# Narrow local attention: the probabilities as the stationary operand, the division after the value product

## The diff under test

The value step swaps its operands: `pT` is stationary (64 rows, 32 columns) and the values move (64 columns), so the product comes out with queries on the partitions, in the part of the scores' banks where the scores were. ScalarE writes the exponentials straight into `prob`, undivided. VectorE's step `norm` is split: `total` sums and inverts, and `onorm` multiplies the value product by the inverse into a new buffer `os`. A new TensorE step `oturn` turns `os` with four transposes into a ring bank, from which ScalarE copies to `oT` as before. The bank of the old product goes to the ring, which has four now. `sums` has four buffers. The order of steps and the delays of all engines are new.

```diff
-    ORDER = [("side", 0), ("score", 0), ("value", 1), ("v", 1), ("out", 0), ("side", 1), ("v", 0), ("k", 0), ("q", 0),
-             ("tk", 0), ("score", 1), ("tq", 0), ("flip", 0), ("q", 1), ("side", 2), ("value", 0), ("tk", 1), ("k", 1),
-             ("tq", 1), ("flip", 1)]
-    SIDE = [(("fshift",), (0, 1)), (("fturn",), (0, 2)), (("gate", 0), (1, 0)), (("gate", 1), (1, 0)),
-            (("gate", 2), (1, 0)), (("up", 0), (1, 1)), (("layer",), (2, 1)), (("shift",), (2, 1)),
-            (("up", 1), (1, 2)), (("up", 2), (2, 2)), (("down",), (3, 2))]
+    ORDER = [("value", 1), ("q", 0), ("score", 0), ("tq", 0), ("side", 0), ("v", 1), ("oturn", 1), ("score", 1), ("tq",
+             1), ("side", 1), ("v", 0), ("k", 0), ("out", 0), ("flip", 0), ("tk", 0), ("side", 2), ("flip", 1), ("q", 1),
+             ("value", 0), ("tk", 1), ("k", 1), ("oturn", 0)]
+    BEHIND = {("value", 0): 0, ("value", 1): 1, ("oturn", 0): 0, ("oturn", 1): 1, ("out", 0): 1}
+    SIDE = [(("fshift",), (0, 2)), (("fturn",), (1, 0)), (("gate", 0), (1, 2)), (("gate", 1), (2, 0)), (("gate", 2), (1,
+            2)), (("up", 0), (2, 0)), (("layer",), (2, 1)), (("shift",), (0, 2)), (("up", 1), (2, 2)), (("up", 2), (2, 2)),
+            (("down",), (3, 1))]
...
-    LATER = {"exp": 2.38, "exp_gap": 0.2, "unflip": 0, "ocopy": 0, "xn": 4.13, "act_ring": 0.14, "copy": 0.61,
-             "square": 1.93, "ssq": 5.02, "rot": 2.19, "newton": 6.48, "max": 0.4, "norm": 5.85, "norm_gap": 1.48,
-             "unflip_dve": 0.71, "dve_ring": 0.56, "cos": 5.45, "add": 7.38, "kmul": 9.18, "rstd": 0}
-
-    RING = ("shift", "proj", "turn", "out", "fshift", "fturn", "gate", "up", "down")
+    LATER = {"exp": 4.19, "exp_gap": 0.28, "unflip": 2.79, "ocopy": 2.68, "xn": 1.44, "act_ring": 1.48, "copy": 1.29,
+             "square": 1.84, "ssq": 2.0, "rot": 1.12, "newton": 7.67, "max": -1.59, "total": 6.48, "onorm": -2.0,
+             "norm_gap": 8.54, "unflip_dve": 0.35, "dve_ring": -0.11, "cos": 4.73, "add": 6.17, "kmul": 12.99, "rstd": 5.5}
...
-        sums = r.sb("sums", [P, 2, GP])
+        SUMS = 4
+        sums = r.sb("sums", [P, SUMS, GP, 2])
+        os = r.sb("os", [P, 2, GP, 2 * DH])
...
-        n_ring = 3
+        n_ring = 4
...
-        o_ps = r.ps("o", [P, GP, P])
+        o_ps = both_ps[:, :, :, 0:GP * DH].rearrange("p s h (j d) -> p s h j d", j=GP)
...
+                                e.wait_ge(*flipped(it, key, 2))
+                                e.wait_ge(*totaled(it, key, 2))
                                 e.wait_ge(*maxed(it, key))
                             h, j = i // GP, i % GP
                             col = 2 * j + h
-                            a = e.activation(s_ps[:, s, h, j], s_ps[:, s, h, j], ACT.Exp, bias=nmx[:, s, col:col + 1],
-                                             scale=rn[:, tt, 2 * u, col:col + 1])
+                            a = e.activation(prob[:, s, j, h * KEYS:h * KEYS + KEYS], s_ps[:, s, h, j], ACT.Exp,
+                                             bias=nmx[:, s, col:col + 1], scale=rn[:, tt, 2 * u, col:col + 1])
...
-                        elif kind == "ocopy":
-                            tt, u = key = step[1:]
+                        elif kind == "oturn":
+                            _, tt, u = step
 
                             reader = ("out", (tt - 2) % TT)
                             e.wait_ge(*ring.written(it, reader, ago(step, reader, 1 if tt < 2 else 0)))
-                            e.wait_ge(*valued(it, key))
-                            e.activation(oT[:, tt % 2, GP * u:GP * u + GP, :], o_ps[:], ACT.Copy).then_inc(ocopied.sem, 1)
+                            e.wait_ge(*ring.written(it, step))
+                            e.activation(oT[:, tt % 2, GP * u:GP * u + GP, :], ring.at(step).rearrange("p (j q) -> p j q", j=GP),
+                                         ACT.Copy).then_inc(ring.empty_of(step), 1)
...
-                        elif kind == "norm":
+                        elif kind == "total":
+                            key = step[1:]
+                            total = sums[:, order_of(key) % SUMS]
+                            e.wait_ge(*exped(it, key))
+                            e.tensor_reduce(total, prob[:, parity(key)].rearrange("p j (h k) -> p j h k", h=2), AX.X,
+                                            ALU.add).then_inc(totaled.sem, 1)
+                            e.drain()
+                            e.reciprocal(total, total)
+                            e.drain()
+                        elif kind == "onorm":
                             key = step[1:]
                             s = parity(key)
-                            e.wait_ge(*flipped(it, key, 2))
-                            e.wait_ge(*exped(it, key))
-                            e.tensor_reduce(sums[:], s_ps[:, s], AX.X, ALU.add)
-                            e.drain()
-                            e.reciprocal(sums[:], sums[:])
-                            e.drain()
-                            e.tensor_tensor(prob[:, s].rearrange("p j (h k) -> p h j k", h=2), s_ps[:, s], spread(sums[:], 3, KEYS),
-                                            ALU.mult).then_inc(scaled.sem, 1)
+                            e.wait_ge(*oturned_for_buffer(it, key, step))
+                            e.wait_ge(*valued(it, key))
+                            e.tensor_tensor(os[:, s].rearrange("p j (h d) -> p h j d", h=2), o_ps[:, s],
+                                            spread(sums[:, order_of(key) % SUMS].rearrange("p j h -> p h j"), 3, DH),
+                                            ALU.mult).then_inc(onormed.sem, 1)
...
-                            e.wait_ge(*unflipped(it, key, 2))
+                            e.wait_ge(*onormed_for_bank(it, key, step))
...
-                            e.wait_ge(*scaled(it, key))
+                            e.wait_ge(*exped(it, key))
...
-                            e.wait_ge(*ocopied(it, key, 1))
                             e.wait_ge(*unflipped(it, key, unflipped.per * lag(step)))
                             e.sem_inc(passed, 1)
                             for j in range(GP):
@@ -1113,15 +1158,22 @@
                                             values = vb[half, par, h, GP * u + j]
                                         else:
                                             values = vmix[half, par, (0, 2, 1, 2)[i], GP * u + j]
-                                        a = e.matmul(o_ps[half, j, cols], values, pT[half, s, j, cols], start=True, stop=True)
+                                        a = e.matmul(o_ps[cols, s, h, j], pT[half, s, j, cols], values, start=True, stop=True)
                             a.then_inc(valued.sem, 1)
+                        elif kind == "oturn":
+                            key = step[1:]
+                            e.wait_ge(*onormed(it, key, onormed.per * (lag(step) - lag(("value",) + key))))
+                            for j in range(GP):
+                                a = e.transpose(bank[:, j * P:j * P + P], os[:, parity(key), j], g.ident[:])
+                            a.then_inc(full, 1)
                         elif kind == "out":
                             tt = step[1]
                             if tt == 0:
 
                                 e.wait_ge(wo_ready, (l + 1) * 16)
-                            done = ("ocopy", tt, last_u)
-                            e.wait_ge(*ocopied(it, done[1:], ocopied.per * ago(step, done)))
+                            for u in range(groups):
+                                turned = ("oturn", tt, u)
+                                e.wait_ge(*ring.read(it, turned, ago(step, turned)))
```

More of the change, by code:

```diff
@@ L379, in narrow_attention_net @@
     FEED = [("fshift",), ("fturn",)] + GATES + UPS + [("down",)]
-    ORDER = [("side", 0), ("score", 0), ("value", 1), ("v", 1), ("out", 0), ("side", 1), ("v", 0), ("k", 0), ("q", 0),
-             ("tk", 0), ("score", 1), ("tq", 0), ("flip", 0), ("q", 1), ("side", 2), ("value", 0), ("tk", 1), ("k", 1),
-             ("tq", 1), ("flip", 1)]
-    SIDE = [(("fshift",), (0, 1)), (("fturn",), (0, 2)), (("gate", 0), (1, 0)), (("gate", 1), (1, 0)),
-            (("gate", 2), (1, 0)), (("up", 0), (1, 1)), (("layer",), (2, 1)), (("shift",), (2, 1)),
-            (("up", 1), (1, 2)), (("up", 2), (2, 2)), (("down",), (3, 2))]
+    ORDER = [("value", 1), ("q", 0), ("score", 0), ("tq", 0), ("side", 0), ("v", 1), ("oturn", 1), ("score", 1), ("tq",
[5 more added lines that the diff above has]
+            (("down",), (3, 1))]
     def tile_steps(tt):
-        nxt, after, prev = (tt + 1) % TT, (tt + 2) % TT, (tt - 1) % TT
+        nxt, after = (tt + 1) % TT, (tt + 2) % TT
         side = [[s for s, at in SIDE if at == (tt, i)] for i in range(3)]
@@ L402, in tile_steps @@
             elif what == "out":
-                steps += [("out", prev)]
-            elif (what, i) == ("value", last_u):
-                steps += [("value", prev, i)]
+                steps += [("out", (tt - BEHIND[what, i]) % TT)]
```

(66 more changed lines are left out.)

## The program it belongs to

```python
for _ in range(6):                      # each layer; B = 8, n = 512, dim 128
    h = shift_tokens(x)                 # half of the channels moved by one token
    q, k, v = split(h @ Wqkv)           # 16 heads of 64
    q, k = rotary(l2norm(q) * qs), rotary(l2norm(k) * ks)
    # each window of 32 queries sees its own 32 keys and the 32 before them
    sim = einsum('bhwie,bhwje->bhwij', q, k2) * 8.0
    sim = where(mask, -max, sim)
    o = einsum('bhwij,bhwje->bhwie', softmax(sim), v2)
    x = x + o.reshape(b, n, 1024) @ Wo
    x = x + feed_forward(layer_norm(shift_tokens(x)))   # gated with gelu
```

## The kernel as it stood

| | before |
|---|---|
| median of 3 runs | 8194.67 us (8189.16 to 8206.83) |
| span of the profiled execution | 8199.6 us |
| PE busy in the whole span | 6649.1 us (81%) |
| DVE | 5510.6 us (67%) |
| ACT | 4960.4 us (60%) |
| POOL | 4324.4 us (53%) |

### One profiled run, no edit

How to read it: one execution, slowest core, us unless ns; L and a number is a source line. 1 busy time by engine, 2 the same in 40 slices (tenths; PEclk the granted TensorE clock), 3 DMA queues, 4 the chain that set the end, 5 groups by cost and what they waited for, 6 DMA issues and landing times. The chain is left out here.

```text
span 8199.6 us, 240739 instructions
## 1 busy us (share of the span) xinstructions
PE 6649.1 (81%) x91538; PEld 4687.3 (57%) x91538; DVE 5510.6 (67%) x11702; ACT 4960.4 (60%) x10684; POOL 4324.4 (53%) x3786
## 2 busy tenths in 40 slices
PE   5777999999999999999999499986888757743367
PEld 2334666666676666666666388884555423322245
DVE  6885777777677777777777377775767668844432
ACT  5545887888788787788788344445767655412022
POOL 5775666666566666666666245553444357722000
PEclk9888999999999999999999699998999878856578
DMA  3322112111112112111111200001010033232001
GB/s 130 128 98 61 47 45 58 44 45 54 48 47 55 48 44 58 46 46 52 50 47 45 77 5 6 6 6 38 21 30 21 19 132 140 102 118 78 22 0 31
DMA packets 344449, 440.57 MB, mean 54 GB/s; under 512 B 151976, under 2 KB 235648, under 8 KB 324416
## 3 DMA queue, kind: packets, MB, share of 16 engines
q1 hardware_dynamic: 335632, 405.19, 16.1%
q10 hardware_dynamic: 1584, 15.21, 0.5%
q0 software_dynamic: 6144, 5.25, 0.4%
HBM read 217.42 MB, written 42.14 MB: 32 GB/s over the span
## 5 line engine op out<-in xcount | busy, mean ns | idle before, releaser
L1059 PE MATMUL L0f_ring<-L0f_wqkv,L0f_hT 128*128 128x512 f32 x2324 | 1168.5, 609 | 29.6 <-ACT L0f_hT L843 14.2
L807 POOL TENSOR_TENSOR L0f_qr<-L0f_qs,L0f_table 128x512 f32<-128x512 f32 x776 | 991.0, 1277 | 366.7 <-ACT L0f_qs L848 256.1
L814 POOL TENSOR_TENSOR L0f_qr<-L0f_qr,L0f_m 128x512 f32<-128x512 f32 x776 | 986.1, 1271 | 163.8 <-issue 98.8
L878 ACT ACTIVATE L0f_scores<-L0f_scores,L0f_nmx,L0f_rn 128x64 f32<-128x64 f32 x3072 | 987.6, 404 | 121.4 <-DVE L0f_nmx L983 120.4
L1116 PEld LDWEIGHTS L0f_o<-L0f_pT,L0f_vmix 64*64 64x64 f32 x18480 | 758.6, 136 | 155.7 <-issue 132.9
L1116 PE MATMUL L0f_o<-L0f_pT,L0f_vmix 64*64 64x32 f32 x18480 | 800.5, 221 | 46.9 <-ACT L0f_pT L886 32.2
L821 POOL TENSOR_TENSOR L0f_qr<-L0f_qr,L0f_rn 128x512 f32<-128x512 f32 x388 | 396.6, 1043 | 717.3 <-DVE L0f_rn L975 716.1
L1116 PE MATMUL L0f_o<-L0f_pT,L0f_vb 64*64 64x32 f32 x6160 | 750.5, 220 | 0.2
L952 DVE TENSOR_TENSOR L0f_m<-L0f_ring,L0f_table 128x512 f32<-128x512 f32 x776 | 523.7, 685 | 146.3 <-ACT L0f_qs L848 139.6
L1116 PEld LDWEIGHTS L0f_o<-L0f_pT,L0f_vb 64*64 64x64 f32 x6160 | 604.3, 137 | 0.8 <-issue 0.5
L848 ACT ACTIVATE L0f_qs<-L0f_ring 128x512 f32<-128x512 f32 x776 | 473.8, 611 | 153.8 <-PE L0f_ring L1059 146.2
(11 more groups left out here) (534 smaller groups left out, 16800.8 us busy)
## 6 DMA issues: line engine op xcount, KB each, us to landing
L0f_vmix<-L0f_vb SPq DMA_DIRECT2D x768, 128.0 KB, 2.4
L0a_bc_all<-L0a_bc_rows SPq DMA_DIRECT2D x32, 2048.0 KB, 11.3
L2a_bc_all<-L2a_bc_rows SPq DMA_DIRECT2D x32, 2048.0 KB, 11.3
L0f_vmix<-L0f_vb SPq DMA_DIRECT2D x672, 64.0 KB, 2.0
L1f_vmix<-L1f_vb SPq DMA_DIRECT2D x96, 128.0 KB, 2.3
L0f_wqkv<-L_ffn_wqkv_dram SPq DMA_DIRECT2D x7, 1536.0 KB, 6.3
L2f_parts<-L2f_zero ACTq DMA_DIRECT2D x8, 1088.0 KB, 12.1
n_s<-mixer_out SPq DMA_DIRECT2D x32, 256.0 KB, 4.8
```

The lines of the kernel that those rows point to most:

```text
L807: e.tensor_tensor(rotated, qs[:, q % QN], spread(cos, 1, 8), ALU.mult).then_inc(cosed.sem, 1)
L814: e.tensor_tensor(rotated, rotated, m2[:, q % SN], ALU.add).then_inc(added.sem, 1)
L878: a = e.activation(s_ps[:, s, h, j], s_ps[:, s, h, j], ACT.Exp, bias=nmx[:, s, col:col + 1], scale=rn[:, tt, 2 * u, col:col + 1])
L1059: e.matmul(bank[:], hT[:, buffer_of(it, step), tt * P:tt * P + P], wqkv[:, layer % 2, col:col + 512], start=True, stop=True).then_inc(full, 1)
```

## Forecast, written ahead of the run

TensorE's sequence of steps, busy 2643 of 2900 us in the attention stage, sets the pace. Net 0.74 us times 384 groups gives 284 us, less 70 us for waits: 215 us gained, 7980 us, between 7880 and 8120.

## Measured

The edit saved 1.8% of the run time.

The changed kernel takes 8053.41 us (median of 4 runs, 8040.35 to 8056.22) against 8191.94 us before: the ratio is 0.9822, with a 95% interval of 0.9809 to 0.9836, so 138 us or 1.8% faster. The forecast was 7980 us, with a range of 7880 to 8120.

The account below looks back on a forecast made before the run.

Parts of the forecast that it names:

- The value step: TensorE's value step in the attention stage: takes the score step's 0.8 us instead of 1.99, 1.2 us less a group.
- "same": Outcome in which the kernel's time stays the same; chance 0.04, against 0.87 for faster and 0.09 for slower.
- The transposes: Four added transposes a group on TensorE, 0.46 us from start to start, like those of q.
- the sum of 284 us: TensorE's path in the attention stage: net 0.74 us less a group, times 384 groups.
- The term that was too small: Some waits grow with TensorE faster: 70 us taken back from the 284 us gain.
- ScalarE's rising share: ScalarE's busy share in the attention stage rises from 77% to about 82% as TensorE gets faster.
- "The other engines keep their loads": Sum's reduction (691 ns) and a 128x512 product remain; the copy to oT (623 ns) only reads another bank.
- "helps": A fourth ring bank helps where new transposes wait for the division and the scores' banks come free later; no size given.
- The slower side: The 64*32 tiles overlap no better, value step stays 1.99 us, transposes add 177 us: 8371 us; chance of slower 0.09.

## Afterwards

### Why the prediction was right, and where it was too high

The measured time, 8053 us, is faster by 138 us; 215 were forecast. The direction and the mechanism held; one term was too small. The gain is clear of noise (ratio 0.981 to 0.984) but under 2%, where a kernel counts as the same here, and the forecast had given "same" a chance of 0.04.

**The value step.** The forecast said that with the probabilities stationary the step would take the score step's 0.8 us instead of 1.99, because it has the score step's form: 64 rows by 32 columns of the array and 64 moving columns. It took 0.78 us, and the value step's matmuls are busy 337 us in the stage instead of 805. This is the main cause of the gain: by the kernel's slices the old form used two of the array's four 64x64 tiles, the new one all eight of its 64x32 tiles. The Trainium skill's page "TensorEngine Tiling (Array Packing)", section "Performance Considerations", names this move, a swap of the stationary and the streamed operand with column tiling where the streamed one is short (32 columns here). The trace agrees: 1.99 to 0.78 us.

**The transposes.** They were put at 0.46 us a group and take 0.46 to 0.53. So the sum of 284 us for TensorE was fair as work. Added up over 48 sequences from the start of each step to the start of the next, idle time left out, the value steps fell from 776 to 315 us and the transposes took 193: 268 us less. TensorE is busy only 213 us less, because its other steps took about 50 us more. An estimate of 36 us of that is the same work at half clock (the half level lasts 123 instead of 51 us; half of the 72 us between them). In a kernel with the same steps in the same order, but with the program of a sequence cut from the next one step earlier, the half level lasts only 20 us, and there the other steps took only 5 us more.

**The term that was too small.** The forecast took back 70 us of the 284 for waits and named ScalarE's rising share. In its place the runs show about 109 us: TensorE's idle time over the 48 sequences rose by 59 us, from 243 to 302, and its other steps by the 50 us above. (The rest of the 146 us between 284 and 138 is the 16 us by which the swap gave less, and about 20 us that lie outside these sequences or between the profiled runs and the medians.) ScalarE was not the cause: with its copy of the turned product done twice, 250 us more work, the kernel took only 34 us more. VectorE's order was. With TensorE's steps shorter, and the division moved behind the value step, a chain of small VectorE instructions (the Newton steps for the inverse roots, about 4 us a tile) stands ahead of two things that TensorE needs: once in a sequence ahead of the division, which the transposes wait about 2.1 us for, and once ahead of the scaling of the keys. These two waits are 113 and 95 us; in the kernel before the first did not exist and the second was 6 us. The test of it: with one Newton round instead of three the changed kernel took 7847 us, 206 less, while the kernel before gained 34 us from the same cut. And with the program cut at another step, so that this one division comes ahead of the Newton steps, it took 7991 us, 62 less, with TensorE doing the same steps in the same order. Its idle time did not fall by that (303 us); the long wait had become several short ones, and what was gained is the clock.

**The clock.** The forecast left it out. In the trace 36 of the 52 idle times of over 2 us are followed by a stretch at 1.2 instead of 2.4 GHz: the score step behind one took 1.09 us instead of 0.86, the turn of q 1.11 instead of 0.66. So such a wait costs more than its length. The kernel with the program cut elsewhere has 20 us at half clock where the changed one has 120 (860 to 4300 us in both), and TensorE's busy time in it is 50 us less. The Trainium skill's page "TensorE: Matmul & The Clock Gate", section "HAM oscillation — how this bites in real kernels", describes a kernel that falls back to the half rate after each wait, with half of the time spent at it as the price. The trace agrees where a 2.5 us stretch with TensorE busy 0.35 us is followed by two with a clock of 0.64 and 0.68, and in the price: 100 us less of the half rate gave 50 us back. It differs in that here 16 of the 52 long waits are not followed by the half rate.

**Moved loads.** "The other engines keep their loads" held for VectorE (2803 to 2846 us over the 48 sequences) and ScalarE (3074 to 3104, the exponentials 441 instead of 404 ns each). That the fourth ring bank "helps" was far too weak: with three banks the changed kernel took 8283 us, 229 more, slower than the one before (8194). And the forecast passed over the new order of steps as if it were neutral. As built here it is a condition: the new value step in the old order took 8740 us, and the old value step in the new order 8616 us, where the two together take 8053. The delays of both were not searched for, so how much of this a better setting would win back is open.

**The slower side.** The forecast's way to 8371 us, that the smaller tiles would overlap no better, did not happen.

**What TensorE's time is worth.** The forecast counted every microsecond of TensorE's work as one of the end's, less a lump. With three of the four transposes left out, 132 us of work, the changed kernel took 58 us less: TensorE's idle time rose from 302 to 355 us, among others before the keys. With the value matmuls issued twice, 300 us of work, it took 374 us more, but that is a sum of two things: the waits for the division and the keys shrank by 140 us, and some 200 us of gaps came up that very likely are waits for instructions. In these two runs time removed was refunded only until the next engine's chain was met; what time added costs by itself they do not show.

The fastest version as exact as the changed kernel cuts the program at the other step: 7991 us. With two Newton rounds instead of three, less exact, it took 7911 us. Attempts to free the keys by putting the Newton steps ahead of the maximum made it worse, 8208 us with three rounds: ScalarE's wait for the maximum rose from 56 to 220 us.

### What to carry to other kernels

When the pacing engine's steps get shorter, look at which chain of each in-order engine ends just before the step that needs it; that chain, not the engine's busy share, is what is met next. Here cutting it was worth 34 us before the change and 206 behind it. Steps sorted within one turn of a loop have a seam at its end, and what is late there is paid in every turn, often together with a stretch of slow clock: in this kernel several short waits cost less than one long one of the same sum. A faster operand form, the buffers for it and the order of steps belong together: each left out alone made this kernel slower than it was at the start.

### What the runs showed of the hardware that was not expected

- A wait of 2.15 us of TensorE could be followed by a stretch of half clock. The changed kernel has 36 such stretches against 6 before, and the kernel with the program cut elsewhere 6 again; but 16 of the changed kernel's 52 idle times of over 2 us were not followed by one.
- Twice the value matmuls cost 374 us for 300 us of work, with 144 us of idle time before them that the profile puts down to no releaser. The matmul records rose from 93014 to 117654, the transfers of 16 KB that bring instructions from 746 to 938, and 195 of the 197 gaps before value and score steps end 1.2 to 1.6 us after such a transfer. That TensorE waited for instructions is inferred from this; no run tested it.
- The exponentials written to SBUF took 441 ns, those written to PSUM 404 (mean of 3072), with the same form of 128x64.
